# A two-hop graph layer: the second hop gathers the first hop's sums, and weighted input rows are kept in edge order

**Trace summary.** How to read it: one execution, slowest core, us unless ns; L and a number is a source line. 1 busy time by engine, 2 the same in 40 slices (tenths; PEclk the granted TensorE clock), 3 DMA queues, 4 the chain that set the end, 5 groups by cost and what they waited for, 6 DMA issues and landing times. The chain is left out here.

```text
span 9234.4 us, 103097 instructions
## 1 busy us (share of the span) xinstructions
PE 4701.9 (51%) x18908; PEld 3408.4 (37%) x18908; DVE 6239.3 (68%) x20125; ACT 3259.6 (35%) x8442; POOL 5203.7 (56%) x5121
## 2 busy tenths in 40 slices
PE   8866100006999433335772111100087878799944
PEld 4422000005888212214552111100055555588833
DVE  7888433337888799998886666679944444455577
ACT  4423000335777111115771000024422222244499
POOL 7866666665555566665555666656677777400000
PEclk9988655558999555558996555555588888899955
DMA  0299788888998444447994333368845555566699
GB/s 20 92 306 309 259 274 269 276 284 270 302 303 297 141 148 146 149 146 244 322 326 137 104 106 105 107 184 271 265 82 84 84 84 84 112 202 202 200 326 348
DMA packets 1143017, 1839.82 MB, mean 199 GB/s; under 512 B 218094, under 2 KB 564898, under 8 KB 1142374
## 3 DMA queue, kind: packets, MB, share of 16 engines
q1 hardware_dynamic: 637094, 927.78, 30.0%
q0 software_dynamic: 257536, 587.44, 25.3%
q10 hardware_dynamic: 247744, 318.00, 9.9%
HBM read 1044.55 MB, written 788.03 MB: 198 GB/s over the span
## 5 line engine op out<-in xcount | busy, mean ns | idle before, releaser
L703 POOL DMA_INDIRECT st<-S,last_i x1176 | 1232.8, 1048 | 864.0 <-issue 472.9
L925 POOL DMA_INDIRECT rows<-T,src_i x784 | 743.3, 948 | 257.6 <-issue 246.9
L642 ACT ACTIVATE xo<-z,shift,rsd 128x256 f32<-128x256 f32 x1568 | 854.5, 596 | 2.2 <-issue 2.2
L938 PE MATMUL psE<-encs,attr 4*128 4x256 f32 x784 | 405.2, 669 | 746.8 <-DMA attr<-in_attr3T 666.2
L952 ACT ACTIVATE psX<-diff 128x32 f32<-128x32 f32 x392 | 78.8, 201 | 1927.9 <-issue 998.6
L1135 POOL DMA_INDIRECT A<-comb,ai x392 | 629.1, 1605 | 157.7 <-issue 140.7
L938 PE MATMUL psE<-fes,attr 64*128 64x8 f32 x784 | 199.5, 363 | 972.4 <-DMA attr<-in_attr64T 756.4
L477 DVE SCALAR_TENSOR_TENSOR sums<-sums,same,rows 128x256 f32<-128x256 f32 x784 | 381.5, 487 | 437.5 <-issue 178.0
L543 PE MATMUL psC<-sums,chain 128*128 128x256 f32 x4 | 2.4, 700 | 1147.5 <-PEq L417 1147.5
L1207 DVE TENSOR_SCALAR eq<-psI,src_f 128x128 f32<-128x128 f32 x392 | 136.5, 348 | 666.1 <-DMA A<-comb,ai 592.4
L938 PEld LDWEIGHTS psE<-encs,attr 4*128 4x128 f32 x784 | 227.3, 319 | 924.4 <-DMA attr<-in_attr3T 791.3
(11 more groups left out here) (233 smaller groups left out, 15631.0 us busy)
## 6 DMA issues: line engine op xcount, KB each, us to landing
X<-xo ACTq DMA_DIRECT2D x588, 256.0 KB
xt<-X SPq DMA_DIRECT2D x588, 256.0 KB
S<-sums SPq DMA_DIRECT2D x392, 272.0 KB
A<-zero SPq DMA_DIRECT2D x392, 256.0 KB
S<-sums SPq DMA_DIRECT2D x392, 256.0 KB
xt<-in_x SPq DMA_DIRECT2D x392, 256.0 KB
T<-tt ACTq DMA_DIRECT2D x196, 280.0 KB
T<-tt ACTq DMA_DIRECT2D x196, 272.0 KB
```

The lines of the kernel that those rows point to most:

```text
L642: ins = e.activation(y[s][:, k, :], z[s][:, k, :], ACT.Identity, bias=shift[s][:, k, :], scale=rsd[s][:, k, :])
L703: e.indirect_dma_start(st[s][:, k, :], None, sums_table, bass.IndirectOffsetOnAxis(ap=last_i[:, c:c + 1], axis=0))\
L925: e.indirect_dma_start(rows[s][:, k, :], None, table, bass.IndirectOffsetOnAxis(ap=src_i[:, c:c + 1], axis=0))\
L938: mm = e.matmul(psE[s % 2][:, k * EW:(k + 1) * EW], attr[s][:, k, :], weights[:], start=True, stop=True)
```

**Timings so far.**

| what | value |
| --- | --- |
| time, median of 3 runs | 9240.59 us |
| time of the profiled execution, its span | 9236.15 us, 9234.4 us |
| VectorE busy | 6239.3 us, 68% |
| GpSimd busy | 5203.7 us, 56% |
| TensorE busy | 4701.9 us, 51% |
| ScalarE busy | 3259.6 us, 35% |
| DMA | 1839.82 MB in 1143017 packets, 199 GB/s over the span |

**Reference program.**

```python
def _gcn_norm(edge_index, edge_weight, num_nodes):
    loops = jnp.arange(num_nodes, dtype=edge_index.dtype)
    src = jnp.concatenate([edge_index[0], loops])
    dst = jnp.concatenate([edge_index[1], loops])
    w = jnp.concatenate([edge_weight, jnp.ones((num_nodes,), edge_weight.dtype)])
    deg = jax.ops.segment_sum(w, dst, num_segments=num_nodes)
    dinv = jnp.where(deg > 0, jax.lax.rsqrt(jnp.maximum(deg, 1e-12)), 0.0)
    return (src, dst, dinv[src] * w * dinv[dst])
h = x
for _ in range(2):
    msg = jax.ops.segment_sum(norm[:, None] * h[src], dst, num_segments=N)
    h = 0.5 * msg + 0.5 * x
h = jax.nn.relu(h) @ W.T + b
x = layernorm(x + h)          # then the attention layers 1 and 2 and a filter layer
```

**Patch.** The pass over the nodes and its table `T` are gone. The input is first copied, inside the chip's memory, to a table `XT` with rows of 264 elements instead of 256; the last eight hold the node's degree factor and the number of its last edge (two are used, the rest are zero), written from `degs` by one transfer at the end of setup. The first hop gathers these wide rows, so the degree factor and the place of the source's sum (`from_i`) arrive with the row; it makes two scaled copies, one for its own running sum and one, `xe`, that it stores in edge order in `XE`. The second hop gathers the first hop's sums `S0` by `from_i`, loads `XE` in order, mixes the two and sums to a second table `S1`. The first layer over the nodes then needs only `S1`, gathered by `last_i`, and `x`, with factors of its own. The broadcast load, the one-hot product and the masked sum of the first hop are gone. The two tables `A` are cleared by the queue of the two attention stages over the edges instead of by that of the hops. Setup has two scans more and a chain of small operations for a factor of each edge's destination (`g_dst`).

```diff
+    XT, XE = dram("XT", NP, XW), dram("XE", NP, D)
+    S0, S1, S = dram("S0", NP + P, D), dram("S1", NP + P, D), dram("S", NP + P, SW)
...
+                        e.dma_start(XT[:, 0:D], x.rearrange("p c d -> (p c) d")).then_inc(widened, 16)
...
+                        link(e.tensor_scalar(degs[:, :, 1], number[:], trash[:], None, ALU.add))
+                        link(e.tensor_copy(degs[:, :, 0], dinv[:]))
+                        assert n[0] == TABLE
...
+                        e.wait_ge(carried, 1)
+                        link(e.tensor_copy(run[:], psB[:, 1:3]))
+                        link(e.tensor_tensor(ahead[:], ahead[:], behind[:], ALU.add))
+                        link(e.tensor_tensor(ahead[:], ahead[:], w_sb[:], ALU.subtract))
+                        link(e.scalar_tensor_tensor(ahead[:], in_first[:], run[:, 0:1], ahead[:], ALU.mult, ALU.add))
+                        link(e.scalar_tensor_tensor(ahead[:], in_last[:], run[:, 1:2], ahead[:], ALU.mult, ALU.add))
+                        link(e.tensor_scalar(ahead[:], ahead[:], 1.0, None, ALU.add))
+                        link(e.tensor_scalar(behind[:], ahead[:], 0.0, None, ALU.is_gt))
+                        link(e.tensor_scalar(ahead[:], ahead[:], 1e-12, None, ALU.max))
+                        link(e.reciprocal(ahead[:], ahead[:]))
+                        link(e.tensor_tensor(ahead[:], ahead[:], behind[:], ALU.mult))
+                        link(e.tensor_scalar(g_dst[:], ahead[:], 0.5, 0.5, ALU.mult, ALU.add))
...
+
+                    @block.sync
+                    def _(e):
+                        e.wait_ge(clamped, TABLE)
+                        e.wait_ge(widened, 16)
+                        e.dma_start(nodes(XT)[:, :, D:XW], degs[:]).then_inc(placed, 16)
+                        e.wait_ge(placed, 16)
...
+        def hop_edges(hop):
+            table, S_hop = ((XT, S0), (S0, S1))[hop]
+            at_i = (src_i, from_i)[hop]
+            W = (XW, D)[hop]
...
-
-                        def stage(i, s):
-                            c = bass.ds(i * (G * NS) + s * G, G)
-                            if hop == 0:
-                                hold(e, *done(hots, i, s, NS))
-                                e.dma_start(srow[s][:], PARTS[c, :].rearrange("(o g) p -> o g p", o=1).to_broadcast([P, G, P]))\
-                                    .then_inc(signal(spread, s), 16)
-                            e.dma_start(nodes(cleared_table)[:, c, :], zero[:, 0:D].rearrange("p (g d) -> p g d", g=1).to_broadcast([P, G, D])).then_inc(filled, 16)
+                        def load(i, s):
+                            hold(e, *done(summed, i, s, NS))
+                            e.dma_start(xe[s][:], nodes(XE)[:, bass.ds(i * (G * NS) + s * G, G), :]).then_inc(signal(held, s), 16)
+
+                        def keep_rows(i, s):
+                            hold(e, *done(scaled, i, s))
+                            e.dma_start(nodes(XE)[:, bass.ds(i * (G * NS) + s * G, G), :], xe[s][:]).then_inc(signal(held, s), 16)
 
                         def store(i, s):
                             c = bass.ds(i * (G * NS) + s * G, G)
                             hold(e, *done(summed, i, s))
-                            e.dma_start(nodes(S0)[:, c, :], sums[s][:]).then_inc(signal(stored, s), 16)
-
-                        unrolled(R, NS, [(stage, 0), (store, LAG + 1)])
-                        for sem, value in total(stored, R):
+                            e.dma_start(nodes(S_hop)[:, c, :], sums[s][:]).then_inc(signal(stored, s), 16)
+
+                        unrolled(R, NS, ([(load, 0)] if hop else [(keep_rows, 2)]) + [(store, NS - 1)])
+                        for sem, value in total(stored, R) + total(held, R):
                             e.wait_ge(sem, value)
-                        e.wait_ge(filled, 16 * R * NS)
...
                             hold(e, *done(summed, i, s, NS))
                             for k in range(G):
                                 c = i * (G * NS) + s * G + k
-                                e.indirect_dma_start(rows[s][:, k, :], None, table, bass.IndirectOffsetOnAxis(ap=src_i[:, c:c + 1], axis=0))\
+                                e.indirect_dma_start(rows[s][:, k, :], None, table, bass.IndirectOffsetOnAxis(ap=at_i[:, c:c + 1], axis=0))\
                                     .then_inc(signal(gathered, s), 16)
...
-                    @block.scalar
-                    def _(e):
-                        def weigh(i, s):
-                            hold(e, *done(gathered, i, s))
-                            if hop == 0:
-                                hold(e, *done(factored, i, s))
-                            for k in range(G):
-                                c = i * (G * NS) + s * G + k
-                                ins = e.activation(rows[s][:, k, :], rows[s][:, k, :], ACT.Copy,
-                                                   scale=w_next[:, c:c + 1] if hop else factor[s][:, k, :])
-                            ins.then_inc(signal(weighted, s), 1)
-
-                        unrolled(R, NS, [(weigh, 0)])
+                    if hop == 0:
+                        @block.scalar
+                        def _(e):
+                            def follow(i, s):
+                                hold(e, *done(gathered, i, s))
+                                e.copy(from_i[:, bass.ds(i * (G * NS) + s * G, G)], rows[s][:, :, D + 1])
+
+                            def weigh(i, s):
+                                hold(e, *done(weighted, i, s))
+                                hold(e, *done(held, i, s, NS))
+                                for k in range(G):
+                                    e.activation(xe[s][:, k, :], rows[s][:, k, 0:D], ACT.Copy, scale=f2[s][:, k, :])
+                                for k in range(G):
+                                    ins = e.activation(rows[s][:, k, 0:D], rows[s][:, k, 0:D], ACT.Copy, scale=f1[s][:, k, :])
+                                ins.then_inc(signal(scaled, s), 1)
+
+                            unrolled(R, NS, [(follow, 0), (weigh, 0)])
```

In the hops' VectorE part, the new operations, the removed look-up, and the order of both:

```diff
+                        def weigh(i, s):
+                            c = bass.ds(i * (G * NS) + s * G, G)
+                            hold(e, *done(gathered, i, s))
+                            hold(e, *done(scaled, i, s, NS))
+                            d = rows[s][:, :, D]
+                            e.tensor_tensor(f1[s][:, :, 0], d, w_sb[:, c], ALU.mult)
+                            e.scalar_tensor_tensor(half[s][:, :, 0], d, 0.5, d, ALU.mult, ALU.mult).then_inc(signal(weighed, s), 1)
+
+                        def square(i, s):
+                            c = bass.ds(i * (G * NS) + s * G, G)
+                            hold(e, *done(weighed, i, s))
+                            e.scalar_tensor_tensor(w_from[:, c], rows[s][:, :, D], 0.5, f1[s][:, :, 0], ALU.mult, ALU.mult)
+                            e.tensor_tensor(half[s][:, :, 0], half[s][:, :, 0], g_dst[:, c], ALU.add).then_inc(signal(squared, s), 1)
+
+                        def weight(i, s):
+                            hold(e, *done(squared, i, s))
+                            e.tensor_tensor(f2[s][:], half[s][:], f1[s][:], ALU.mult).then_inc(signal(weighted, s), 1)
+
+                        def mix(i, s):
+                            hold(e, *done(gathered, i, s))
+                            hold(e, *done(held, i, s))
+                            for k in range(G):
+                                ins = e.scalar_tensor_tensor(rows[s][:, k, :], rows[s][:, k, :], w_from[:, bass.ds(i * (G * NS) + (s * G + k), 1)],
+                                                             xe[s][:, k, :], ALU.mult, ALU.add)
+                            ins.then_inc(signal(scaled, s), 1)
+
                         def add(i, s):
-                            hold(e, *done(weighted, i, s))
-
+                            hold(e, *done(scaled, i, s))
                             hold(e, *done(stored, i, s, NS))
                             for k in range(G):
-                                last = sums[s][:, k - 1, 0:D] if k else sums[(s - 1) % NS][:, G - 1, 0:D]
-                                ins = e.scalar_tensor_tensor(sums[s][:, k, 0:D], last, same[:, bass.ds(i * (G * NS) + (s * G + k), 1)],
-                                                             rows[s][:, k, :], ALU.mult, ALU.add)
+                                last = sums[s][:, k - 1, :] if k else sums[(s - 1) % NS][:, G - 1, :]
+                                ins = e.scalar_tensor_tensor(sums[s][:, k, :], last, same[:, bass.ds(i * (G * NS) + (s * G + k), 1)],
...
-                        def one_hot(i, s):
-
-                            hold(e, *done(spread, i, s))
-                            hold(e, *done(found, i, s, NS))
-                            e.tensor_scalar(hot[s][:], srow[s][:], pcol[:], None, ALU.is_equal).then_inc(signal(hots, s), 1)
-
-                        def mask(i, s):
```

(103 more changed lines are left out.)

142 lines of the change are left out of this document (39 added, 103 removed).

**Estimate beforehand.** It took the kernel, where the change acts, to be bound by transfers, not arithmetic. Terms of -582 - 25 - 5 + 20 + 210 gave about -380 us, so 8860 us, between 8700 and 9010 us.

**After the run.** The edit saved 3.7% of the run time.

The kernel is faster: 8887.62 us median of 8 runs (8872.94 to 8904.82) against 9232.79 us (9216.51 to 9250.23), a ratio of 0.9627 with a 95% interval of 0.9613 to 0.964. (The 9240.59 us given above for the kernel before is the median of three of these runs.) The profiled execution has a span of 8897.0 us.

A forecast was written before the change was run, and what follows sets the result against it.

The forecast's parts named there:

- The main cause: Pass over the nodes: its removal takes off 582 us, all on the path because barriers separate the stages.
- Two terms: Setup grows by about 210 us; the first hop takes about 565 us, 25 less.
- The write of small pieces: End of setup: 50176 pieces of 32 bytes, not hidden, at 50 to 80 ns each, 160 to 250 us.
- my slow case: End of setup: each small piece costs near 0.25 us, 780 us for the write; kernel ends at about 9430 us.
- That chain: Setup: small operations add some 20 us.
- The copy of 51 MB: Setup: the copy to the wide table starts early, at DMA share 0.06 over 398 us, and should be hidden.
- The first hop was costed by its bytes: First hop: about 157 MB instead of 180 at 270 to 303 GB/s gives about 565 us, 25 less.
- The rival: First hop, from follow-up runs: wide rows make gathers slow; narrow rows then give 600 us or less; no chance given.
- Bound by transfers: Pass over the nodes and second hop: DMA engines 81 to 82% busy at 268 to 270 GB/s, not arithmetic, set the time.
- the term of the second hop: Second hop: a clearing is exchanged for a load of the same size, so it stays near 570 us.
- The first layer over the nodes: First node layer: 51 MB less gains nothing, or 10 us, as TensorE is busy 858.5 us of 870.
- The clears: Attention stages: they have room, but clearings competing with the gathers may cost 20 us in all.

**Why the prediction was right, and why two of its terms were not.**

**The main cause, as predicted.** A pass over the nodes that gathers, mixes and stores one table stood between two barriers and cost 568.9 us; it is gone. (I had put 582 us for it, from a stretch with borders a little too wide.) Put back alone into the changed kernel it cost 569 us (span 9466.4 against 8897.0 us), and the stages beside it kept their times within 2 us. A whole stage on the path is worth its full length, and nothing else in the change comes near it. The other stretches give back 232 us of it, and 337 us are left, 3.7%. I had forecast 380 and 8860 us; it became 8887.6 us.

**Two terms were wrong and cancelled each other.** Setup was to grow by 210 us and grew by 24.9; the first hop was to shrink by 25 us and grew by 149.9. The errors are -185 and +175 us, and that they cancelled is luck: with setup as I had it and the hop as it was, the time would have been near 9070 us, above the 9010 that I gave as the slowest. The total was right for reasons that were half wrong.

**The write of small pieces was mis-sized.** The step was: 50176 pieces of 32 bytes, 3136 for each of 16 DMA engines, at 50 to 80 ns a piece, an estimate from the mean of all packets of the main queue. The write took 38.0 us, which is 12 ns a piece, and done twice it moved the first hop by 38.2 us. The mean that I took, 70 ns, was that of packets of 1.46 KB beside other traffic, and it turned out to say nothing about a piece of 32 bytes. Nor is the time of a packet the pace of an engine: in the tail of the write the mean busy share of the DMA engines is 1.89, so packets overlap. (The 0.25 us a piece of my slow case, 780 us, had no row behind it at all.) The Trainium skill, DMA: Bandwidth & Descriptors, Measured, gives about 10.5 ns a packet for the 64 packets of a 4 KB load issued from GpSimd, and doesn't say on how many engines they ran. As the price of a piece on each of 16 engines that makes an estimated 33 us for the write, as the price over all engines an estimated 527 us; the 38.0 us of the trace agree with the first reading alone. The first 13 us of the write (issued at 376.0) also lay beside VectorE's chain of small operations, so setup grew by less than the write. That chain, for which I had put 20 us, cost nothing: it ended at 389.2 us, and at 389.5 us in the kernel before, because with less to prepare the loop of one-hot products ended 8 us earlier. The copy of 51 MB was hidden, as forecast: it had ended by 250 us.

**The first hop was costed by its bytes, and it was bound by a round trip.** The step was: 157 MB instead of 180 at the same rates, so a little shorter. It moved 157 MB at 210 GB/s in 754.8 us, with no computing engine over 52% busy and the DMA engines at 66%. The cause is the order of the work on VectorE. The new small operations of step t wait for the gather of step t, and the sum of step t-2 stands behind them in VectorE's order. The gather into a buffer waits for that buffer's sum. Of four buffers, two steps are then the most that can be in flight, and a round of two steps took 7.7 us on average; in the one shown it was issue at 703.18, rows there at 708.90, the next gather at 711.32. In the kernel before, the sum of step t-2 stood behind the one-hot of step t and the masked sum of step t-1, which need a small load that runs ahead and no gather. With the sum one step behind instead of two, and nothing else changed, the hop took 586.8 us and the kernel 8748.5 us; with seven buffers and the order left alone, 593.2 us and 8749.0 us. By the ratios to the kernel before, which was measured beside each, the kernel gains 162 and 164 us. The rival, that rows of 1056 bytes are slow to gather, is worth 33 us: with rows of 1024 bytes the hop still took 721.7 us. The Trainium skill, Perfetto Trace Analysis, Optimization Strategy, says that the same gap over and over on an engine that should be saturated can mean too few buffers; GpSimd's stops of 2.8 to 3.4 us behind four gathers agree with that here. Seven buffers brought its waiting for sums from 241 to 80 us; the other order of VectorE's work brought it to 37, with no buffer more.

**"Bound by transfers" was wrong for the other stages too, though it cost nothing in the sum.** I read 270 GB/s and a DMA share of 0.82 in the pass over the nodes and the second hop as their limit. With the clear of 51 MB moved back into the second hop it ran at 352 GB/s, with a DMA share of 0.98, and took 16 us more. What all the hops that aren't held up share is the pace of the gathers, 2.9 to 3.0 us for a step of two columns (568.9, 571.9, 581.7, 586.8 and 593.2 us for 196 steps, the end of each stage counted in), of which GpSimd is busy two thirds; why the pace is 1.45 us a gather in these stages and not the 1.25 us of the start of a stage, I haven't settled. So the term of the second hop (no change, measured +9.8 us) came out right more likely because the new hop has the same gathers than because it moves the same bytes; what sets the pace of the gathers was not tried.

**The first layer over the nodes** gained nothing from 51 MB less, as predicted: TensorE is the limit there (busy for 858.5 of 870 us before), and it went from 898.3 to 899.9 us.

**The clears** cost 20 us in the first attention over the edges (1159.9 before, 1180.3 after, 1160.4 with the clears back in the hops; 1181 to 1184 in the five other experiments, which have the clear there), and nothing measurable in the second (1180.2, 1178.2 and 1184.1 us). I had 20 for both. Kept in the hops they would have cost 107 us in this form of the kernel, so moving them was part of the gain. But 81 of the 107 us fall on the first hop, the one with the bad order; what the clears would cost in it with the order mended was not tried.

**What stays open.** The third layer over the nodes grew from 629.6 to 657.0 us, and it is as long (659.6) with the clears back in the hops, so these aren't the cause. The only edit in it is that one VectorE operation (`mix`) now stands behind `ln_measure`. The traces speak for it: VectorE is busy for 94% of that stage before (579.7 of 616 us, 599.2 of 646 after), so its order counts there. `ln_measure` used to follow the statistics that it reads with `ln_shift` and `mix` between; now only the small `ln_shift` is between, and VectorE stands idle before it. In the kernel before, then after:

```profile
L621 DVE BATCH_NORM_AGGREGATE mean_var<-row_stats 128x2 f32<-128x6 f32 x392 | 47.2, 162 | 0.3
L584 DVE BATCH_NORM_AGGREGATE mean_var<-row_stats 128x2 f32<-128x6 f32 x392 | 48.9, 166 | 16.6 <-DVE row_stats L576 1.2 <-issue 0.6
```

The second layer has the same edit and the same new idle time (17.5 us), and yet is 6 us shorter (707.6 and 701.9 us); VectorE had room there, 84% busy before. That the moved operation is the cause was not tried with the order put back.

**What to carry to other kernels.**

Before a stage is costed by bytes or by busy time, follow one buffer around: which instruction frees it, what stands ahead of that instruction in its engine's order, and how many steps can then be in flight; the stage can't be shorter than its steps times the round trip divided by that number. An operation that waits for step t's data and stands ahead of the one that frees step t-2 takes buffers away without using any. And a forecast whose total is right should still be held against each stage: here two errors of 180 us hid each other, and behind one of them lay some 160 us still to be had.

**What the runs showed of the hardware that I had not expected.**

50176 pieces of 32 bytes, written from the on-chip memory to rows 1056 bytes apart, landed in 38.0 us with the DMA engines otherwise idle. The DMA engines carried 352 GB/s in the second hop with a gather, a store, a load and a clear at once, where the same hop without the clear ran at 272 GB/s with a DMA share of 0.83: such a share was not yet a limit. The share isn't bounded by 1 either: it was 1.89 in the tail of the write of small pieces, at 44 GB/s. And more traffic hurt the stage with the lower rate: 51 MB more cost 16 us in the second hop, where by the order of the work four steps of gathers may be in flight, and 81 us in the first, where only two may.
